# A graph attention layer on one core: VectorE makes 46 of the 128 mask compares of a wide pass, where it made 48 or 50

## The chip, the cores and the metric

The kernel runs on one core of one Trainium2 chip. The metric is the device time of one execution in microseconds (us), taken as the median of several runs. Under it lies one profiled execution, whose trace gives the start and the duration of every instruction on TensorE (PE), VectorE (DVE), ScalarE (ACT), GpSimd (POOL) and on the DMA queues.

## The reference

The layer has 8192 nodes and 4 heads of 32 features. The adjacency is dense storage of a sparse 0/1 matrix. Cut to what matters:

```python
h_prime = (x @ weight.T).reshape(n, heads, f_out)
alpha_src = jnp.sum(h_prime * att_src, axis=-1)
alpha_dst = jnp.sum(h_prime * att_dst, axis=-1)
C = alpha_src[None, :, :] + alpha_dst[:, None, :]
tau = adj_t * jnp.exp(jnp.maximum(0.2 * C, C))
att_weights = tau / jnp.sum(tau, axis=1, keepdims=True)
z = jnp.einsum('mnh,nhf->mhf', adj_t * att_weights, h_prime)
x = layernorm(x + z.reshape(n, heads * f_out) + bias)
```

Since exp(max(0.2 C, C)) is a product of a factor of the source and one of the target on either side of C = 0, a weight needs only the sign of C at each edge. So the kernel makes, for each head and source block, a 0/1 mask of C > 0, cuts it to the edges, and lets TensorE multiply masks with prepared value columns.

## The kernel before

**Passes, groups, compares.** The targets are cut into 7 chunks (`BLOCKS`: 6 blocks of 128, five times 10, and 8), and each chunk is done in two passes of two heads each, so there are 14 passes k = 0 to 13. Passes 0 and 1 are 768 targets wide, passes 2 to 11 are 1280 wide, 12 and 13 are 1024 wide. A pass goes over the 64 source blocks in 32 groups g of two blocks. A group has four compares (two blocks by two heads), each over 128 partitions and the width of the pass. So a pass has 128 compares. `dve_share(k, g)` says how many of the four VectorE makes (line 579, a `tensor_scalar` with is_gt); ScalarE makes the rest (line 507, an activation with a steep Sigmoid, saturating to 0 or 1). The two write different parts of the same mask slot.

**VectorE's other work.** When both engines have written group i, VectorE ands the four masks with the adjacency (`and_adj`, line 705). In split groups (`split(k, g)`: g = 1, 4, ..., 28 of passes from 2 on), it also makes the edges outside the mask with an xor (`xor_adj`, line 713), which TensorE waits for in that group. In program order its turn for group i is: compare of i, at the turn of a pass the halves below, xor of i-2, and of i-1.

**Ring.** There are `RING` = 6 mask slots. Both comparing engines wait before group i until TensorE has done group i-6 (`slot_free`).

**Turn of a pass.** The sums of a pass stand in all 8 banks of PSUM, and the next pass writes the same banks. TensorE's first matmuls of pass k wait for `bank_free`, bank pair by bank pair. To free them, ScalarE copies the low halves out (`copy_lows`, lines 515 and 518) and VectorE adds the other halves (`add_halves`, lines 725 and 728). Neither engine does this when the sums are ready: it stands at a fixed place in its program, in group `turn_group(k)` of the next pass, which is 2 for passes 2 and 3, 3 for the last pass, and 4 for the others. ScalarE does it after its first compare of that group, VectorE after its compares of that group. Below, "turn k" is this place at the start of pass k. GpSimd then weighs and adds the sums, divides, and in odd passes normalises (lines 326 to 340 and 459), beside VectorE's work.

**Queues.** GpSimd issues the adjacency loads and SyncE the loads of scores and values; what they wait for is counted in groups done.

Lines 107 to 136 hold the tables that set the order; lines 495 to 509 are ScalarE's compares of a group, and lines 689 to 715 VectorE's work on a group.

Of the kernel before, what the change touches and what calls it, by code (L numbers as in the profile page):

```python
# [21 lines left out]
def gat_kernel(nc, x, xT, adj, weight, weightT, att_src, att_dst, bias, out):  # L22
# [84 lines left out]
    def split(k, g):  # L107

        return k >= 2 and g % 3 == 1 and g < NG - 1
# [19 lines left out]
    def dve_share(k, g):  # L129

        if k == 0:
            return 2 if g < EARLY else 1
        if k == 1:
            return 2 if g % 2 == 0 and g != 4 or g % 8 == 5 else 1

        return 1 if split(k, g) or g in ((5, 12, 20, 30) if k % 2 else (5, 9, 14, 18, 20, 30)) else 2

    with ExitStack() as ctx:
        def sb(name, shape, dt):
# [154 lines left out]
        def compares(k, g):  # L294

            order = [(h, t) for t in range(G) for h in range(HP)]
            n = dve_share(k, g)
            return order[:n], order[n:]
# [647 lines left out]
```

## Time and profile before

| | us |
|---|---|
| median of 3 runs | 1449.01 |
| lowest and highest run | 1446.92 and 1450.05 |
| profiled execution, device time | 1448.55 |
| its span, first to last instruction | 1446.7 |
| VectorE busy | 1416.1 (98%) |
| TensorE busy | 1357.7 (94%) |
| ScalarE busy | 1344.7 (93%) |
| GpSimd busy | 429.5 (30%) |

The profiled execution's own time exceeds its span by 1448.55 - 1446.7 = 1.85 us. It lies 0.46 us under the median, so a difference that is worked out on its trace can be read against the median directly. Three engines are all over 90% busy, so the averages alone don't say which of them sets the time; the waits at the turns do.

### The profile page before, as it was taken

What the parts mean: (1) busy time and instruction counts of PE and PEld (TensorE: products, weight loads), DVE (VectorE), ACT (ScalarE), POOL (GpSimd) and SP (SyncE); (2) the same over time, 40 slices, a digit from 0 to 9 for tenths busy, and PEclk for the clock granted to TensorE, in tenths of its full rate; (3) what the DMA queues carried; (4) which work ended last, traced back from release to release, by engine and by line L of the source; (5) the groups of instructions that cost most, each with busy time, mean ns of one, the idle gap of its engine ahead of it and who ended that gap; (6) DMA issues with size and microseconds to landing.
All of it is one profiled execution on the core that took longest, in us unless ns stands there. A gap on an engine that the chain in (4) does not pass through costs nothing.

```text
span 1446.7 us, 59890 instructions
## 1 busy us (share of the span) xinstructions
PE 1357.7 (94%) x27934; PEld 1347.0 (93%) x27934; DVE 1416.1 (98%) x1640; ACT 1344.7 (93%) x1216; POOL 429.5 (30%) x244
## 2 busy tenths in 40 slices
PE   6877999989989989999989999989999989999996
PEld 6877999989989989999989999989999989999996
DVE  6999989999999999999999999999999999999998
ACT  4899999989989989999989999989999989899993
POOL 1101121722122752021842012922023921036410
PEclk8899999999999999999999999999999999999999
DMA  9994999456879357889367888278877167775200
GB/s 194 180 209 110 161 135 144 94 130 62 79 95 136 86 137 68 72 122 135 83 124 72 82 114 134 71 133 75 103 100 122 61 119 64 87 122 105 80 3 17
DMA packets 91073, 152.56 MB, mean 105 GB/s; under 512 B 3772, under 2 KB 78152, under 8 KB 90824
## 3 DMA queue, kind: packets, MB, share of 16 engines
q0 software_dynamic: 59136, 67.12, 51.4%
q1 hardware_dynamic: 31376, 80.75, 15.7%
q8 instruction: 219, 3.59, 1.0%
q10 hardware_dynamic: 312, 0.86, 0.2%
q14 instruction: 30, 0.25, 0.0%
HBM read 332.73 MB, written 17.31 MB: 242 GB/s over the span
## 4 chain that ended last, share of the span: by engine, by line
PE 61%; DVE 15%; ACT 12%; issue 6%; DMA 4%; SPq 0%; POOLq 0%; DVEq 0%; POOL 0%
PE psum L879 38%; PE psum L883 13%; ACT masks_raw L507 12%; PE psum L888 10%; DVE masks_raw L579 7%; DVE masks_raw L705 5%; DMA vals_dram<-vals 4%; DVE flat L713 1%; PE psum L848 1%; DVE bn L736 0%; DVE adj L617 0%; DVE flat L663 0%; DMA vals<-in_xT_dram 0%; ACT stage L515 0%; DVE mv L741 0%
## 5 line engine op out<-in xcount | busy, mean ns | idle before, releaser
L879 PE MATMUL psum<-vals,masks_raw 128*128 128x132 f16 (+1 forms) x16384 | 1330.3, 213 | 69.1 <-DVE masks_raw L705 28.9
L507 ACT ACTIVATE masks_raw<-drow,s_steep 128x1280 fp8e4<-128x1280 f32 (+2 forms) x1115 | 1301.1, 1256 | 58.6 <-PE psum L888 39.7
L879 PEld LDWEIGHTS psum<-vals,masks_raw 128*128 128x128 fp8e4 x16384 | 1178.2, 97 | 77.1 <-issue 54.0
L883 PE MATMUL psum<-vals,adj 128*128 128x132 f16 x4992 | 903.1, 222 | 1.3 <-issue 1.3
L705 DVE TENSOR_TENSOR masks_raw<-masks_raw,adj 128x2560 uint16<-128x2560 uint16 (+2 forms) x448 | 634.9, 1418 | 0.7 <-issue 0.7
L579 DVE TENSOR_SCALAR masks_raw<-drow,s_neg 128x1280 fp8e4<-128x1280 f32 (+2 forms) x677 | 573.5, 874 | 2.0 <-PE psum L883 1.5
L883 PEld LDWEIGHTS psum<-vals,adj 128*128 128x128 fp8e4 x4992 | 485.0, 97 | 2.1 <-issue 2.1
L888 PE MATMUL psum<-vals,flat 128*128 128x66 f16 x4640 | 297.1, 193 | 2.9 <-issue 2.7
L888 PEld LDWEIGHTS psum<-vals,flat 128*128 128x128 fp8e4 x4640 | 283.5, 97 | 3.3 <-issue 3.2
L413 POOL DMA_DIRECT2D adj<-in_adj_dram x112 | 95.5, 854 | 586.7 <-PE psum L888 452.2
L459 POOL TENSOR_SCALAR x_res<-x_res,mv,rstd 128x128 f32<-128x128 f32 x56 | 188.6, 3379 | 0.6
L888 PE MATMUL psum<-vals,adj 128*128 128x66 f16 x1760 | 175.7, 193 | 0.0
L713 DVE TENSOR_TENSOR flat<-masks_raw,adj 128x2560 uint16<-128x2560 uint16 (+1 forms) x120 | 172.7, 1439 | 0.0
L888 PEld LDWEIGHTS psum<-vals,adj 128*128 128x128 fp8e4 x1760 | 136.9, 97 | 0.1
L326 POOL TENSOR_TENSOR stage<-stage,flat_w 128x660 f32<-128x660 f32 (+2 forms) x13 | 31.4, 2419 | 153.8 <-DVE stage L725 153.8
L334 POOL TENSOR_TENSOR stage<-stage,den_inv 128x640 f32<-128x640 f32 (+2 forms) x13 | 23.8, 1827 | 142.4 <-DVE den_inv L732 142.4
L419 POOL TENSOR_SCALAR rstd<-mv 128x10 f32<-128x10 f32 (+2 forms) x8 | 15.7, 1967 | 125.4 <-DVE mv L741 125.4
L515 ACT ACTIVATE stage<-psum 128x264 f32<-128x264 f32 x54 | 21.1, 390 | 24.5 <-PE psum L883 21.7
L725 DVE TENSOR_TENSOR stage<-stage,psum 128x264 f32<-128x264 f32 x54 | 21.7, 420 | 10.9 <-ACT stage L515 8.8
L340 POOL TENSOR_TENSOR x_res<-x_res,stage 128x640 f32<-128x640 f32 (+2 forms) x13 | 28.7, 2206 | 1.9
L484 ACT ACTIVATE vals<-flat 128x1056 f16<-128x1056 f32 (+2 forms) x18 | 18.2, 1012 | 7.2 <-DVE flat L663 7.2
L421 POOL TENSOR_TENSOR rstd<-rstd,half 128x10 f32<-128x10 f32 (+2 forms) x8 | 24.3, 3032 | 0.7
(68 smaller groups left out, 187.5 us busy)
## 6 DMA issues: line engine op xcount, KB each, us to landing
adj<-in_adj_dram POOLq DMA_DIRECT2D x80, 640.0 KB, 12.0
vals<-vals_dram SPq DMA_DIRECT2D x48, 792.0 KB, 6.5
drow<-dst_scores_dram SPq DMA_DIRECT2D x10, 1280.0 KB, 8.4
vals_dram<-vals SPq DMA_DIRECT2D x16, 792.0 KB, 7.0
adj<-in_adj_dram POOLq DMA_DIRECT2D x16, 512.0 KB, 8.4
adj<-in_adj_dram POOLq DMA_DIRECT2D x16, 384.0 KB, 25.9
vals<-in_xT_dram SPq DMA_DIRECT2D x8, 512.0 KB, 7.3
x_res<-in_x_dram SPq DMA_DIRECT2D x5, 640.0 KB, 4.7
```

The lines of the kernel that those rows point to most:

```text
L326: return engine.tensor_tensor(branch(js, 1), branch(js, 1), f.to_broadcast([P, js.stop - js.start, HP, W]), ALU.mult)
L340: return engine.tensor_tensor(xv, xv, branch(js, 0)[:, :, :, 0:FO], ALU.add)
L413: pool.dma_start(adj8[:, u * UNIT * G:(u + 1) * UNIT * G, 0:P * BLOCKS[c]], adj_u[u][:, :, b * P:(b + BLOCKS[c]) * P]).then_inc(adj_loaded ...
L421: nc.gpsimd.tensor_tensor(rstd[:, js], rstd[:, js], half[:, js], ALU.pow).then_inc(rstd_ready, 1)
L459: last = nc.gpsimd.tensor_scalar(x_res[:, j], x_res[:, j], mv[:, j, 0:1], rstd[:, j], ALU.subtract, ALU.mult)
L507: last = nc.scalar.activation(masks[:, i % RING, h, t, 0:width(k)], d[:, h], ACT.Sigmoid, scale=STEEP, bias=s_steep[:, n, hh:hh + 1], satu ...
L579: return nc.vector.tensor_scalar(masks[:, (NG * k + g) % RING, h, t, 0:width(k)], scores_row(k)[:, h], s_neg[:, n, hh:hh + 1], None, ALU.i ...
L705: nc.vector.tensor_tensor(m, m, group_adj(i), ALU.bitwise_and).then_inc(masks_ready, 1)
L713: nc.vector.tensor_tensor(flat16[:, splits_before(i) % RZ, :, :, 0:m16], masks16[:, i % RING, :, :, 0:m16], group_adj(i), ALU.bitwise_xor) ...
L879: nc.tensor.matmul(psum[:, bank, o:o + w], masks[:, i % RING, h, t, js], vals[:, n, h, 0:w], start=n == 0 and o == 0, stop=False, skip_gro ...
L883: return nc.tensor.matmul(o, adj8[:, n, js], vals[:, n, :, VA:VT], start=False, stop=n == NT - 1, skip_group_check=True)
L888: last = nc.tensor.matmul(psum[:, bank, o + VQ:o + VA], edges, vals[:, n, h, VA:VT], start=False, stop=n == NT - 1, skip_group_check=True)
```

## The change

In every pass from the third on, the list of non-split groups in which VectorE makes only one of four compares is replaced by another one. Before, there were 4 such groups in an odd pass and 6 in an even one; now there are 8 in both. With the 10 split groups, in which VectorE makes one as before, its compares in a pass go from 50 (odd) and 48 (even) to 46: 128 minus the three or two of ScalarE in each group. ScalarE's go from 78 and 80 to 82. Over the ten wide passes 30 compares change engine, and over passes 12 and 13 six.

```diff
-        return 1 if split(k, g) or g in ((5, 12, 20, 30) if k % 2 else (5, 9, 14, 18, 20, 30)) else 2
+        return 1 if split(k, g) or g in (3, 5, 9, 15, 18, 20, 27, 30) else 2
```

In an odd pass ScalarE so gets a compare more in groups 3, 9, 15, 18 and 27 and one fewer in group 12; in an even pass one more in groups 3, 15 and 27 and one fewer in group 14. TensorE, GpSimd and SyncE have the same instructions in the same order as before.

VectorE, at turn 2: L725 are the last halves of pass 1, L705 the and of group 1, L579 the compares of group 3, L713 the xor of group 1, which TensorE waits for.

```order
@@ -249,5 +249,5 @@
 L725 TENSOR_TENSOR stage<-stage,psum 128x264 x3
 L705 TENSOR_TENSOR masks_raw<-masks_raw,adj 128x2560
-L579 TENSOR_SCALAR masks_raw<-drow,s_neg 128x1280 x2
+L579 TENSOR_SCALAR masks_raw<-drow,s_neg 128x1280
 L713 TENSOR_TENSOR flat<-masks_raw,adj 128x2560
 L705 TENSOR_TENSOR masks_raw<-masks_raw,adj 128x2560
```

Between the and of group 1 and its xor there now stands one compare instead of two. Turn 3 has the same change.

ScalarE, from turn 4 to turn 6: L515 and L518 are copies of low halves, L507 the compares between two turns.

```order
@@ -59,5 +65,5 @@
 L518 ACTIVATE stage<-psum 128x132
 L515 ACTIVATE stage<-psum 128x264 x2
-L507 ACTIVATE masks_raw<-drow,s_steep 128x1280 x80
+L507 ACTIVATE masks_raw<-drow,s_steep 128x1280 x82
 L515 ACTIVATE stage<-psum 128x264
 L518 ACTIVATE stage<-psum 128x132
@@ -65,5 +71,5 @@
 L518 ACTIVATE stage<-psum 128x132
 L515 ACTIVATE stage<-psum 128x264 x2
-L507 ACTIVATE masks_raw<-drow,s_steep 128x1280 x78
+L507 ACTIVATE masks_raw<-drow,s_steep 128x1280 x82
 L515 ACTIVATE stage<-psum 128x264
 L518 ACTIVATE stage<-psum 128x132
```

ScalarE has 82 compares between any two turns there, where it had 80 and 78 in alternation; what else it does is the same.

## Rows read from the trace of the kernel before

**Rows 1.** The page, part 1: busy us, share of the span, instructions.

```profile
PE 1357.7 (94%) x27934; PEld 1347.0 (93%) x27934; DVE 1416.1 (98%) x1640; ACT 1344.7 (93%) x1216; POOL 429.5 (30%) x244
```

**Rows 2.** Waits of all engines: waiter, releaser, us in total, times, longest.

```profile
ACT masks_raw L507 <- PE psum L888: 39.7, 46, 3.5
...
PE psum L879 <- DVE stage L728: 24.0, 7, 4.8
ACT stage L515 <- PE psum L883: 21.7, 23, 8.7
```

**Rows 3.** Timeline at turn 9: start, us, engine, line, shape, count [idle before].

```profile
942.34 0.39 ACT L515 ACTIVATE stage<-psum 128x264 f32<-128x264 f32 x1
...
947.59 0.87 DVE L579 TENSOR_SCALAR masks_raw<-drow,s_neg 128x1280 fp8e4<-128x1280 f32 x1
948.38 0.42 DVE L725 TENSOR_TENSOR stage<-stage,psum 128x264 f32<-128x264 f32 x1
...
949.15 0.33 PE L879 MATMUL psum<-vals,masks_raw 128*128 128x132 f16 x2 [4.81 <-DVE stage L728]
```

**Rows 4.** Timeline at turns 10 and 8.

```profile
1053.67 0.41 DVE L725 TENSOR_TENSOR stage<-stage,psum 128x264 f32<-128x264 f32 x1
...
1054.43 0.27 PE L879 MATMUL psum<-vals,masks_raw 128*128 128x132 f16 x2 [1.91 <-DVE stage L728]
...
842.31 0.27 PE L879 MATMUL psum<-vals,masks_raw 128*128 128x132 f16 x2 [0.85 <-DVE stage L728]
```

**Rows 5.** Windows turn 3 to 13: us, PE, PEld, DVE, ACT, POOL busy, clock, DMA, GB/s.

```profile
302.80:410.70 107.90, 103.75 (x2213) 103.38 (x2211) 107.03 (x100) 105.14 (x89) 18.65 (x14) 0.97 0.78 103
410.70:518.00 107.30, 102.63 (x2212) 102.31 (x2210) 107.30 (x119) 102.61 (x87) 53.34 (x22) 0.98 0.59 95
518.00:628.30 110.30, 104.35 (x2210) 103.59 (x2208) 110.00 (x104) 100.80 (x84) 19.16 (x15) 0.97 0.82 104
628.30:730.90 102.60, 102.00 (x2223) 101.52 (x2221) 102.19 (x113) 102.05 (x86) 52.72 (x22) 1.00 0.60 98
730.90:839.50 108.60, 102.72 (x2202) 101.91 (x2200) 108.60 (x104) 100.40 (x86) 19.20 (x15) 0.98 0.81 106
839.50:942.30 102.80, 101.52 (x2210) 100.81 (x2208) 102.80 (x114) 102.22 (x86) 51.94 (x22) 1.00 0.59 98
942.30:1050.50 108.20, 102.69 (x2212) 102.39 (x2210) 108.20 (x103) 100.53 (x84) 19.93 (x15) 0.98 0.80 106
1050.50:1155.40 104.90, 102.88 (x2212) 102.46 (x2210) 104.90 (x116) 102.59 (x87) 53.01 (x22) 0.98 0.59 96
1155.40:1262.90 107.50, 102.62 (x2211) 102.23 (x2209) 107.50 (x103) 98.50 (x84) 18.94 (x15) 0.98 0.70 91
1262.90:1347.30 84.40, 81.68 (x1699) 80.52 (x1697) 84.40 (x112) 82.98 (x84) 42.74 (x22) 1.00 0.61 107
```

**Rows 6.** Compares by line and form: count, busy us, mean ns, idle before.

```profile
L507 ACT ACTIVATE masks_raw<-drow,s_steep 128x1280 fp8e4<-128x1280 f32 x790 | 996.2, 1350 | 37.2 <-PE psum L888 36.9
L507 ACT ACTIVATE masks_raw<-drow,s_steep 128x1024 fp8e4<-128x1024 f32 x158 | 165.1, 1135 | 3.0 <-PE psum L888 2.8 <-PE psum L883 0.2
...
L579 DVE TENSOR_SCALAR masks_raw<-drow,s_neg 128x1280 fp8e4<-128x1280 f32 x490 | 443.2, 932 | 1.0 <-PE psum L883 0.7 <-PE psum L888 0.3
...
L579 DVE TENSOR_SCALAR masks_raw<-drow,s_neg 128x1024 fp8e4<-128x1024 f32 x98 | 75.6, 799 | 0.0
```

**Rows 7.** Timeline at turn 3.

```profile
302.81 0.39 ACT L515 ACTIVATE stage<-psum 128x264 f32<-128x264 f32 x1 [3.25 <-PE psum L883]
...
307.01 3.81 DVE L579 TENSOR_SCALAR masks_raw<-drow,s_neg 128x1280 fp8e4<-128x1280 f32 x2
...
312.38 0.27 PE L879 MATMUL psum<-vals,masks_raw 128*128 128x66 f16 x2 [4.01 <-DVE flat L713]
```

**Rows 8.** Timeline at the end.

```profile
1419.78 3.21 ACT L507 ACTIVATE masks_raw<-drow,s_steep 128x1024 fp8e4<-128x1024 f32 x3
...
1427.28 2.35 DVE L705 TENSOR_TENSOR masks_raw<-masks_raw,adj 128x2048 uint16<-128x2048 uint16 x2
```

## The prediction

> **What bounds the kernel now.** I read the page's busy shares first: VectorE 98%, TensorE 94%, ScalarE 93% [rows 1]. Then the waits, to see who waits for whom. TensorE waits 24.0 us in 7 pauses for VectorE's line 728, the adding of the halves; ScalarE waits 39.7 us in 46 pauses for TensorE at its compares, and 21.7 us at its copies [rows 2]. VectorE is in no large row. So VectorE never rests, TensorE loses time to it at the turns, and ScalarE has rests.
>
> Turn 9 shows the mechanism [rows 3]. ScalarE starts its copies at 942.34 without a wait before them. VectorE is still at a compare at 947.59 and starts its adds at 948.38, six microseconds after the copies began. TensorE starts pass 9 at 949.15 after 4.81 us of idling. At turn 10 the adds start at 1053.67 and TensorE has lost 1.91 us; at turn 8 it lost 0.85 us, which is about what a turn costs when nobody is late [rows 4].
>
> The windows from one turn's first copy to the next turn's say the same for whole passes [rows 5]. From turn 3 to turn 13 they run 1044.5 us (302.8 to 1347.3). Summing the ten rows' columns: VectorE busy 1042.9, TensorE 1006.8, ScalarE 997.8. In passes 7 to 10 VectorE's busy time equals the length of each window. The bound there is VectorE. ScalarE is full in even windows too (102.22 of 102.80) and rests in odd ones (100.40 of 108.60).
>
> **What each moved compare costs.** In wide passes ScalarE's compares take 996.2 / 790 = 1.26 us each and VectorE's 443.2 / 490 = 0.90 us; in the 1024 wide passes 165.1 / 158 = 1.045 and 75.6 / 98 = 0.77 [rows 6]. VectorE's 0.90 holds some compares drawn out beside GpSimd, as the two that took 3.81 us [rows 7]; two undisturbed ones would take less, so 0.90 is the upper end. I take it, since it decides nothing below.
>
> **The sum from turn 3 to turn 13.** Odd passes move 4 compares and even ones 2. Between the two turns that is 4 for pass 3, 8 for the four even passes 4 to 10, 16 for the four odd passes 5 to 11: 28 wide ones, and 2 narrow ones of pass 12. VectorE loses one more, of group 3 in pass 13, which stands before its adds.
> - VectorE: 1042.9 - 28 x 0.90 - 3 x 0.77 = 1015.4.
> - ScalarE: 997.8 + 28 x 1.26 + 2 x 1.045 = 997.8 + 35.3 + 2.1 = 1035.2.
> - TensorE: 1006.8 + ten turns at the undisturbed 0.8 = 1014.8.
>
> ScalarE becomes the longest, 1035.2 against the 1044.5 of now, a gain of 9.3 us, although VectorE is freed of 27.5. Of the 46.7 us in which ScalarE rests here (1044.5 - 997.8) the change fills 37.4. By parity: even windows go to about 102.2 + 2.5 = 104.7 and odd ones to 100.5 + 5.0 = 105.5.
>
> Can ScalarE run without rests? It waits for two things. One is the slot of six groups ago. Its long wait there comes in odd passes, because TensorE began them late; when TensorE starts a pass some 1.6 us after ScalarE's first copy (copy 0.7, add 0.8), not 6.8 us as at turn 9, the slot is free before ScalarE asks. The even passes show it: ScalarE nearly full, hardly any wait. The other is the sum of the last pass, which TensorE needs to have finished. With windows of 105 us and TensorE's 101.5 to 104, it has. If ScalarE is the last at the turns, TensorE waits there 1 to 3 us, and its clock may fall each time: granted 0.97 or 0.98 in windows with a pause, with 102.7 to 104.4 us busy, against 1.00 and 101.52 in the window after turn 8 [rows 5]. Even 103.5 + 0.8 stays under 104.7, so that costs nothing, but by little.
>
> **Weighed against a rule.** The rows show that moved work costs 1.26 where it saved 0.90, and that the receiver has 46.7 us of rest. The Trainium skill, "Perfetto Trace Analysis", section "Optimizing Scalar/DVE Operations", says that when DVE is saturated, offloading some work to Scalar may make sense. Read as the whole account, with the donor's side alone, it would give the second case below.
>
> **Turns 2 and 3.** Here the xor that TensorE waits for comes after one compare instead of two. At turn 3 the pair took 3.81 us and TensorE idled 4.01 [rows 7]; half of it, 1.9 us, goes, and nearly as much at turn 2. It is no separate gain: ScalarE, with two more compares in pass 2 (2.5 us), arrives at turn 3 at 299.56 + 2.5 = 302.1 where it now waits 3.25 us until 302.81. It keeps 0.7 us of it.
>
> **The end.** ScalarE reaches turn 13 at 302.1 + 1035.2 = 1337.3, where it was 1347.3. Its last compare ended at 1419.78 + 3.21 = 1422.99, 75.7 us after turn 13 [rows 8]. With four more of 1.045 that is 1337.3 + 75.7 + 4.2 = 1417.2. The last and takes 1.2 us more: 1418.4, where it ended at 1427.28 + 2.35 = 1429.6. Thus ScalarE's lead of 6.6 us at the end is spent as well. From the last and to the end of the span stood 1446.7 - 1429.6 = 17.1 us, TensorE's last two groups and the epilogue, unchanged: span 1435.5. With the 1.85 us around it 1437.4; I add 1 us for short waits of ScalarE that no row excludes: **1438.5**, 10 us or 0.7% under the profiled execution and the median alike.
>
> **Rivals.**
> - *Forecast: ScalarE takes over, without rests.* 1433 to 1444. For it: the even windows, where it runs full. 62%.
> - *The whole relief arrives.* VectorE is freed of 30 x 0.90 + 6 x 0.77 = 31.6 us, TensorE's sum allows 29.7: 1448.55 - 29.7 = 1419. ScalarE would have to do 1035 us of compares and copies in 1015, which rows 5 and 6 speak against; only a partial form is open. 6%.
> - *The relief is spent.* If ScalarE keeps about 1 us of waits in each pass, 1035.2 becomes 1045 and nothing is gained: 1446 to 1451. For it: two short waits of 0.3 to 0.5 us a pass are enough, and TensorE's margin is under 1 us if its clock falls at every turn. 18%.
> - *Slower: ScalarE's waits are the ring's, not VectorE's.* If of the 46.7 us only the long wait of each of four odd passes goes (4 x 3.5 = 14), 32.7 stay and the stretch takes 1035.2 + 32.7 = 1067.9, 23 us more: 1471. It decides against the change from 9.3 us of waits on. For it: ScalarE has 46 waits for slots, not only five [rows 2]. Against: most stand in passes that TensorE started late. 14%.
>
> That the change doesn't do what it says is out: the order of both engines shows 82 and 46.
>
> **How the numbers follow.** About 0.2%, or 2.9 us, is what a measurement of this kernel can tell from no change, so faster means under 1446.1. Faster: the first two cases and a quarter of the third, 0.62 + 0.06 + 0.04 = 0.72. The rest of the third is the same, 0.14; slower is the fourth, 0.14. The range 1428 to 1452 leaves out most of the second case (5%) and the fourth (13%).
>
> **What would show it.** Right: TensorE's waits for line 728 fall, VectorE gets waits for ScalarE's compares (at the ands) or copies in each pass, ScalarE is busy over 99% of the windows between turns, these run 104.5 to 106 in both parities, and turn 13 comes near 1337. If ScalarE is still the one that waits for slots in odd passes, or VectorE is still busy through whole windows of 107 to 108 us, the step that makes ScalarE the bound is wrong. If the windows run over 107 with ScalarE waiting, the fourth case holds.

## The result and the profile after

| | before | after |
|---|---|---|
| median | 1449.14 us (4 runs) | 1436.32 us (4 runs) |
| lowest and highest | 1446.92 and 1450.05 | 1431.42 and 1437.32 |
| ratio, 95% interval | | 0.9907 [0.9881, 0.9933] |
| profiled execution's span | 1446.7 us | 1435.4 us |
| mean granted clock of TensorE | 0.977 | 0.985 |

The changed kernel is 0.9% faster, and the whole interval lies below 1. The forecast was 1438.5 us, with a span of 1435.5.

The page of the changed kernel, part 1 (busy time) and the first line of part 4 (the chain that ended last, by engine):

```profile
PE 1346.3 (94%) x27934; PEld 1335.5 (93%) x27934; DVE 1390.7 (97%) x1604; ACT 1381.0 (96%) x1252; POOL 417.5 (29%) x244
...
ACT 49%; PE 39%; DMA 5%; DVE 4%; issue 2%; SPq 0%; POOLq 0%; DVEq 0%; POOL 0%; ACTq 0%
```

And the same line of part 4 of the kernel before:

```profile
PE 61%; DVE 15%; ACT 12%; issue 6%; DMA 4%; SPq 0%; POOLq 0%; DVEq 0%; POOL 0%
```

Against [rows 1] VectorE lost 25.4 us and ScalarE gained 36.3. In the chain, ScalarE goes from 12% to 49% and VectorE from 15% to 4%: the end now hangs mostly on ScalarE's compares.

The windows of the changed kernel from one turn's first copy to the next turn's, turn 3 to turn 13, with the columns of [rows 5]:

```profile
302.60:414.00 111.40, 104.95 (x2243) 104.24 (x2240) 108.41 (x100) 110.86 (x94) 16.86 (x14) 0.98 0.78 102
414.00:518.60 104.60, 102.37 (x2205) 102.11 (x2206) 104.07 (x114) 104.29 (x90) 51.20 (x22) 0.98 0.58 95
518.60:624.80 106.20, 101.73 (x2184) 100.92 (x2182) 104.23 (x97) 104.56 (x89) 16.78 (x14) 0.98 0.84 108
624.80:729.80 105.00, 103.06 (x2242) 102.54 (x2239) 104.14 (x114) 104.54 (x89) 53.44 (x22) 1.00 0.60 97
729.80:836.10 106.30, 101.48 (x2180) 100.80 (x2181) 104.07 (x97) 104.72 (x89) 17.17 (x14) 0.98 0.83 107
836.10:941.00 104.90, 103.01 (x2240) 102.45 (x2237) 104.13 (x114) 104.46 (x90) 53.42 (x22) 1.00 0.58 95
941.00:1045.80 104.80, 102.21 (x2196) 101.78 (x2197) 103.62 (x97) 104.38 (x90) 16.83 (x14) 0.98 0.84 110
1045.80:1150.00 104.20, 102.15 (x2223) 101.52 (x2220) 103.64 (x114) 104.20 (x90) 53.43 (x22) 1.00 0.58 96
1150.00:1254.40 104.40, 100.73 (x2178) 100.52 (x2179) 102.47 (x97) 102.36 (x90) 17.39 (x14) 0.98 0.71 93
1254.40:1338.80 84.40, 81.79 (x1713) 81.26 (x1711) 83.58 (x111) 83.88 (x85) 43.13 (x22) 1.00 0.60 107
```

The windows that begin at turns 6 and 7, 102.6 and 108.6 us before, have become 105.0 and 106.3. ScalarE is busy in 1028.3 of the 1036.2 us, VectorE in 1022.4, TensorE in 1003.5.

The waits of the changed kernel (waiter, releaser, us in total, times, longest):

```profile
PE psum L879 <- DVE stage L728: 16.1, 6, 4.2
ACT stage L515 <- PE psum L883: 10.8, 15, 3.0
DVE stage L725 <- ACT stage L518: 9.7, 6, 2.3
...
DVE stage L725 <- ACT stage L515: 8.9, 11, 3.0
...
PE psum L879 <- issue: 6.6, 10, 1.4
ACT masks_raw L507 <- PE psum L888: 5.4, 10, 1.2
...
PE psum L888 <- issue: 3.6, 4, 1.6
...
PE psum L883 <- issue: 3.0, 4, 1.1
```

Against [rows 2], ScalarE's waits for a slot fall from 39.7 us in 46 pauses to 5.4 in 10, and TensorE's for line 728 from 24.0 to 16.1. VectorE waits 18.6 us at its adds for ScalarE's copies. Part of that is old: before the change it was 10.7 us. In the stretch from turn 3 to turn 13 alone, its idle time before line 725 went from 2.6 us to 10.7.

Turns 9 and 10 of the changed kernel (start, duration, engine, line, then the idle time before):

```profile
941.00 0.38 ACT L515 ACTIVATE stage<-psum 128x264 f32<-128x264 f32 x1
...
941.64 0.87 DVE L579 TENSOR_SCALAR masks_raw<-drow,s_neg 128x1280 fp8e4<-128x1280 f32 x1
942.43 0.42 DVE L725 TENSOR_TENSOR stage<-stage,psum 128x264 f32<-128x264 f32 x1
...
943.20 0.28 PE L879 MATMUL psum<-vals,masks_raw 128*128 128x132 f16 x2 [2.52 <-DVE stage L728]
...
1045.79 0.38 ACT L515 ACTIVATE stage<-psum 128x264 f32<-128x264 f32 x1
...
1046.36 0.43 DVE L725 TENSOR_TENSOR stage<-stage,psum 128x264 f32<-128x264 f32 x1 [1.75 <-ACT stage L518]
...
1047.14 0.28 PE L879 MATMUL psum<-vals,masks_raw 128*128 128x132 f16 x2 [0.48 <-DVE stage L728]
```

At turn 9 VectorE starts its adds 1.43 us after ScalarE's first copy, where it was 6.04 us [rows 3]. At turn 10 it stands waiting for the copy and starts 0.57 us after it began. All the even turns from 4 to 12 look like turn 10, with waits of 1.1 to 2.0 us for the copy, and at the odd ones from 5 to 13 VectorE starts its adds 1.4 to 1.9 us after the first copy without a wait. So at the even turns ScalarE is the last, while at the odd ones VectorE still comes about 0.8 us later than it could: ScalarE took over, but not at every turn.

### The profile page after: what moved, and what is told of

It reads as the page before. It is cut to its first block, busy times and chain, and to the rows that moved or that the text cites. A ratio compares the mean times of both kernels' runs of the same rounds, so it can differ in the third digit from the quotient of the medians.

```text
span 1435.4 us, 59890 instructions
## 1 busy us (share of the span) xinstructions
PE 1346.3 (94%) x27934; PEld 1335.5 (93%) x27934; DVE 1390.7 (97%) x1604; ACT 1381.0 (96%) x1252; POOL 417.5 (29%) x244
## 4 chain that ended last, share of the span: by engine, by line
ACT 49%; PE 39%; DMA 5%; DVE 4%; issue 2%; SPq 0%; POOLq 0%; DVEq 0%; POOL 0%; ACTq 0%
ACT masks_raw L507 48%; PE psum L879 24%; PE psum L883 9%; PE psum L888 6%; DMA vals_dram<-vals 4%; DVE masks_raw L579 1%; DVE masks_raw L705 1%; ACT stage L515 1%; DVE flat L713 0%; DMA drow<-first_dst_scores_dram 0%; DMA first_dst_scores_dram<-drow 0%; DMA vals<-in_xT_dram 0%; DVE flat L663 0%; PE psum L848 0%; DVE bn L736 0%
## 5 line engine op out<-in xcount | busy, mean ns | idle before, releaser
L507 ACT ACTIVATE masks_raw<-drow,s_steep 128x1280 fp8e4<-128x1280 f32 (+2 forms) x1151 | 1340.7, 1262 | 23.9 <-DMA drow<-first_dst_scores_dram 17.8
L705 DVE TENSOR_TENSOR masks_raw<-masks_raw,adj 128x2560 uint16<-128x2560 uint16 (+2 forms) x448 | 634.1, 1416 | 4.3 <-issue 3.5
L579 DVE TENSOR_SCALAR masks_raw<-drow,s_neg 128x1280 fp8e4<-128x1280 f32 (+2 forms) x641 | 543.7, 872 | 5.6 <-PE psum L888 3.3
L459 POOL TENSOR_SCALAR x_res<-x_res,mv,rstd 128x128 f32<-128x128 f32 x56 | 182.9, 3278 | 0.6
L713 DVE TENSOR_TENSOR flat<-masks_raw,adj 128x2560 uint16<-128x2560 uint16 (+1 forms) x120 | 175.3, 1461 | 0.0
L725 DVE TENSOR_TENSOR stage<-stage,psum 128x264 f32<-128x264 f32 x54 | 21.9, 422 | 18.7 <-ACT stage L518 9.7
L515 ACT ACTIVATE stage<-psum 128x264 f32<-128x264 f32 x54 | 20.0, 387 | 11.5 <-PE psum L883 10.8
```

Of the source, the lines that this page charges most:

```text
L459: last = nc.gpsimd.tensor_scalar(x_res[:, j], x_res[:, j], mv[:, j, 0:1], rstd[:, j], ALU.subtract, ALU.mult)
L507: last = nc.scalar.activation(masks[:, i % RING, h, t, 0:width(k)], d[:, h], ACT.Sigmoid, scale=STEEP, bias=s_steep[:, n, hh:hh + 1], satu ...
L515: last = nc.scalar.activation(stage[:, js].rearrange("p j h s w -> p j (h s) w"), halves(js)[:, :, :, 1], ACT.Copy, scale=1.0 / LO)
L579: return nc.vector.tensor_scalar(masks[:, (NG * k + g) % RING, h, t, 0:width(k)], scores_row(k)[:, h], s_neg[:, n, hh:hh + 1], None, ALU.i ...
L705: nc.vector.tensor_tensor(m, m, group_adj(i), ALU.bitwise_and).then_inc(masks_ready, 1)
L713: nc.vector.tensor_tensor(flat16[:, splits_before(i) % RZ, :, :, 0:m16], masks16[:, i % RING, :, :, 0:m16], group_adj(i), ALU.bitwise_xor) ...
```

## Experiments

**Does each kernel have room for ScalarE and for VectorE?** Two spare compares of one engine in each pass from the third on, put into the kernel before and into the changed one. They write to a tile that is never read, and stand before the signal that the engine's part of the group is done, so they delay that signal as a compare in use would. The edit for ScalarE, after the last compare of groups 10 and 22 (VectorE's has the same place and form; the line that sets up the tile is left out here):

```diff
+                if k >= 2 and g in (10, 22):
+                    last = nc.scalar.activation(spare[:, 0:width(k)], d[:, h], ACT.Sigmoid,
+                                                scale=STEEP, bias=s_steep[:, n, hh:hh + 1], saturate=False)
                 last.then_inc(act_masks, 1)
```

The kernel before, with ScalarE's spare compares:

> The kernel before, with two more compares of ScalarE in every pass from the third on (groups 10 and 22), written to a spare tile that nobody reads: 20 wide ones of 1.26 us and 4 of 1.045 us, 29.4 us of work. Theory (before the change VectorE sets the time and ScalarE rests 46.7 us between turns 3 and 13): most of it fits into the rests; the time rises by 0 to 6 us, to 1449 to 1455. Rival (ScalarE's waits belong to the ring and are not to be filled): it rises by 20 to 29 us, to 1469 to 1478.

The changed kernel, with ScalarE's:

> The changed kernel with the same two spare compares of ScalarE in every pass from the third on, 29.4 us of work. Theory (ScalarE now sets the time without rests): the time rises by nearly all of it, 26 to 30 us, to 1462 to 1466. Rival (TensorE or VectorE still sets the time and ScalarE has rests): it rises by under 10 us.

The kernel before, with VectorE's:

> The kernel before, with two more compares of VectorE in every pass from the third on (groups 10 and 22), written to a spare tile that nobody reads: 20 wide ones of 0.80 to 0.90 us and 4 of 0.77, 19 to 21 us of work. Theory (VectorE sets the time): the time rises by all of it, to 1468 to 1471. Rival (the turns or TensorE set it): under 8 us more.

The changed kernel, with VectorE's:

> The changed kernel with the same two spare compares of VectorE, 19 to 21 us of work. Theory (ScalarE sets the time, VectorE has a slack of some 2 us in a pair of passes): the slack of some 10 us takes a part, the time rises by 8 to 13 us, to 1444 to 1450. Rival (VectorE still sets the time): it rises by 19 to 21 us, to 1455 to 1458.

| spare work | in the kernel before | in the changed kernel |
|---|---|---|
| ScalarE, 29.4 us | 1450.08 us, ratio 1.0010 [0.9997, 1.0022] | 1456.31 us, 1.0056 [1.0041, 1.0071] |
| VectorE, 19 to 21 us | 1464.43 us, 1.0110 [1.0095, 1.0125] | 1445.22 us, 0.9977 [0.9967, 0.9987] |

All ratios here and below are to the kernel before. Taken by ratios (differences x 1449 us), ScalarE's 29.4 us of spare work cost 1.4 us before and 21.6 after the change; VectorE's cost 15.9 before and 10.1 after. The intervals are some 2 us wide to either side for the two costs before, and some 4 us for the two after, which are differences of two ratios. The 1.4 us can't be told from nothing. The windows from turn 3 to turn 13 of the four, in the order of the expectations:

```profile
304.10:1350.20 1046.10, 1007.97 (x21591) 1001.51 (x21589) 1044.86 (x1081) 1019.28 (x872) 347.60 (x179) 0.99 0.69 100
```

```profile
305.20:1357.00 1051.80, 1008.82 (x21594) 1001.83 (x21591) 1024.99 (x1052) 1050.29 (x904) 340.16 (x180) 0.99 0.69 99
```

```profile
302.40:1360.20 1057.80, 1012.54 (x21571) 1006.38 (x21568) 1056.99 (x1099) 999.50 (x852) 340.47 (x180) 0.98 0.68 99
```

```profile
302.70:1347.40 1044.70, 1003.92 (x21572) 997.43 (x21570) 1036.58 (x1069) 1028.77 (x883) 337.81 (x180) 0.99 0.69 100
```

In the first, ScalarE's busy time (fifth number) grew by 21.5 us and the window by 1.6: before the change its rests could be filled, which is the premise of the whole forecast, and the rival that they belong to the ring falls. In the second ScalarE is busy 1050.3 of 1051.8 us; after the change ScalarE has little room. In the third VectorE is busy 1057.0 of 1057.8. The time rose by less than was expected in two of them, and both missed their range. In the changed kernel ScalarE's spare work cost 21.6 us instead of 26 to 30: of the 7.8 us that are missing to 29.4, 6.4 went into rests that the changed kernel still had (7.9 us there, 1.5 here), and in the stretch ScalarE's busy time rose by 22.0 us for work priced at 24.8. In the kernel before, VectorE's cost 15.9 us instead of 19 to 21. There too the price was too high: in the stretch VectorE's busy time rose by 14.1 us for 20 spare compares (1042.9 to 1057.0), 0.70 each, and the window by 13.3. And turn 3 came no later (302.4 us for 302.8), so the two spare compares of pass 2 cost nothing; VectorE waited 1.89 us there before.

The fourth shows VectorE with room for about half of its spare work, as the theory had it. It also says that the changed kernel has no single bound: VectorE's work still costs half of its length.

**Count or parity, and one step further.** The list of groups is all that differs. It is given for odd and for even passes:

```diff
 odd_only:   (3, 5, 9, 15, 18, 20, 27, 30) if k % 2 else (5, 9, 14, 18, 20, 30)
 even_only:  (5, 12, 20, 30) if k % 2 else (3, 5, 9, 15, 18, 20, 27, 30)
 place46:    (5, 9, 12, 14, 18, 20, 27, 30)
 ve44:       (3, 5, 9, 12, 15, 18, 20, 24, 27, 30)
```

Only the odd passes changed:

> Only the odd passes have the new list (46 compares on VectorE), the even ones the old (48). Theory by sums of a pair of windows: VectorE 106.8 + 102.2 = 209.0, ScalarE 102.2 + 105.5 = 207.7, so VectorE sets the even windows and ScalarE the odd ones, 209 to 212 us a pair against 212.1 before and 210.2 after: 1436 to 1444. Rival (ScalarE's sum alone sets the time): 207.7 a pair is the shortest of all, 1430 or under.

It took 1437.69 us, ratio 0.9928 [0.9911, 0.9944].

Only the even passes changed:

> Only the even passes have the new list (46), the odd ones the old (50). Theory: VectorE 105.2 + 105.4 = 210.6 a pair of windows against 212.1 before, 1.5 less in each of five pairs: 1439 to 1444. Rival (the gain comes from relief in the odd passes, whose turns are late): no change, 1448 to 1451.

It took 1442.09 us, ratio 0.9956 [0.9940, 0.9971].

The same count at other groups:

> The same count as the changed kernel, 46 in every pass, but the groups with one compare on VectorE are (5, 9, 12, 14, 18, 20, 27, 30) instead of (3, 5, 9, 15, 18, 20, 27, 30), so nothing is relieved between the and and the xor of group 1 at turns 2 and 3. Theory (the count decides): within 2 us of the changed kernel, 1435 to 1438. Rival (the places decide, group 3 first): a good part of the gain goes, 1441 or more.

It took 1437.90 us, ratio 0.9933 [0.9914, 0.9952].

Two compares more to ScalarE:

> Two compares more go to ScalarE: VectorE makes 44 in every pass from the third on (groups 12 and 24 added to the list), ScalarE 84. Theory (ScalarE sets the time): 20 x 1.26 + 4 x 1.045 = 29.4 us more than the changed kernel, 1464 to 1467. Rival (VectorE's load still matters most): faster than the changed kernel or the same.

It took 1456.62 us, ratio 1.0059 [1.0043, 1.0075].

By ratios, the odd passes alone bring 10.4 us, the even ones alone 6.4, both together 13.5. The parts add up to 16.8, more than the whole, as the theory wants it where a second engine becomes the bound; but the intervals of the three are too wide to show the difference of 3.3 us. Both parities gain, so the rival by which only the odd turns matter is out, and so is the one by which ScalarE's sum alone sets the time (1430 or under for the odd passes alone). No effect of the places within the pass is shown: 0.9933 against 0.9907, with intervals that overlap, which leaves room for a few microseconds. The last one settles the direction: 12 x 2 compares further, ScalarE's side costs 22.0 us, as its spare compares did (21.6), although VectorE has less to do than in any other kernel here. It missed its range of 1464 to 1467, mostly for the same reason as the spare compares: ScalarE's rests in the stretch went from 7.9 us to 2.2. The balance lies near 46, and it is steep on ScalarE's side.

**Can the balance be bettered?** Three other splits first, then one other order:

```diff
 e46_o47:    (3, 5, 9, 15, 20, 27, 30) if k % 2 else (3, 5, 9, 15, 18, 20, 27, 30)
 e45_o47:    (3, 5, 9, 15, 20, 27, 30) if k % 2 else (3, 5, 9, 12, 15, 18, 20, 27, 30)
 e46_o48:    (3, 9, 15, 20, 27, 30) if k % 2 else (3, 5, 9, 15, 18, 20, 27, 30)
```

> The changed kernel, but VectorE makes 47 compares in the odd passes (group 18 taken from the list), 46 in the even ones. Theory (the longer of two nearly equal engines sets each window, and in the odd windows that is ScalarE with 104.5 us of work against VectorE's 102.4): odd windows fall by up to 1.25 us, five or six of them, 1430 to 1434. Rival (ScalarE's time between turns is set elsewhere, by TensorE's 103 us and its turn): the same as the changed kernel, 1435 to 1438.

It took 1436.24 us, ratio 0.9905 [0.9889, 0.9922].

> VectorE makes 45 compares in the even passes (group 12 added to the list), 47 in the odd ones. The sums of a pair of windows: ScalarE 105.7 + 103.3 = 209.0, VectorE 104.8 + 103.2 = 208.0, the most even split of the work in both parities. Theory (sums of a pair decide, windows lend to each other over the ring): 1430 to 1434. Rival (each window by itself): the even windows grow by 1.25 us, 1436 to 1440.

It took 1435.98 us, ratio 0.9917 [0.9900, 0.9934].

> VectorE makes 46 compares in the even passes and 48 in the odd ones. Pair sums: VectorE 105.6 + 104.0 = 209.6, ScalarE 104.4 + 102.0 = 206.4. Theory: VectorE sets the time again, 209.6 a pair against 210.1 as measured in the changed kernel: 1434 to 1437. Rival (ScalarE's load alone decides): 1430 or under.

It took 1435.42 us, ratio 0.9905 [0.9891, 0.9920].

The first two were expected at 1430 to 1434 and missed it: the time stayed where the changed kernel is, as the rival of the first said. The third came out as its theory had it. These three ratios and the changed kernel's lie within 0.12% of each other, while the compares of an odd pass on VectorE vary from 46 to 48. There is a plateau. The stretch from turn 3 to turn 13 shows what bounds its far end: in the third split VectorE is busy in 1029.1 of 1032.1 us (99.7%) and ScalarE in 1016.3, so there VectorE sets the time again. In the first split neither engine is full (VectorE 1027.2 and ScalarE 1023.2 of 1036.3 us), and something else takes time. There, TensorE's pauses that the profile gives no releaser for are, in sum, the largest of all kernels here (its waits):

```profile
PE psum L879 <- issue: 9.5, 16, 1.7
...
PE psum L888 <- issue: 5.8, 9, 1.1
...
PE psum L883 <- issue: 2.4, 4, 1.3
```

That is 17.7 us, against 13.2 in the changed kernel, 7.5 in the kernel before and 7.3 in the second split. One of them, and ScalarE's compares around it:

```profile
786.66 0.23 PE L888 MATMUL psum<-vals,flat 128*128 128x66 f16 x2 [0.91 <-issue]
...
778.98 8.87 ACT L507 ACTIVATE masks_raw<-drow,s_steep 128x1280 fp8e4<-128x1280 f32 x7
788.38 6.37 ACT L507 ACTIVATE masks_raw<-drow,s_steep 128x1280 fp8e4<-128x1280 f32 x5 [0.54 <-PE psum L888]
```

TensorE stops for 0.91 us in the middle of a group; after that ScalarE waits 0.54 us for the slot. So such a pause can reach another engine. It need not: in the changed kernel TensorE stops for 1.62 us before 781.52, and ScalarE makes 28 compares in a row from 766.48 on, past that pause, without a rest, while VectorE waits 0.82 us for a slot before its compare at 787.00. Nor do the sums of these pauses order the kernels. The profiled spans are 1435.2 us with 17.7 us of pauses, 1435.4 with 13.2, 1431.3 with 7.3 and 1430.2 with 9.4 (the third split), which fits; but the same 46 compares at other groups have 1436.1 us with 10.1, more span than the changed kernel with fewer pauses. These are single executions. What makes the pauses, and whether they hold the first split back, stays open; a run that tells it apart wasn't made.

The other order leaves the split at 46 and moves VectorE's adds ahead of one compare:

```diff
+                if k >= 5 and k % 2 and g == turn_group(k):
+                    add_all_halves(k - 1)
                 compare(k, g)
-                if k and g == turn_group(k):
+                if k and g == turn_group(k) and not (k >= 5 and k % 2):
```

> The changed kernel, but at the turns of the odd passes from 5 on VectorE adds the halves before its compare of that group, not after it. VectorE's adds, 1.4 to 1.9 us behind ScalarE's first copy at these turns, then come 0.8 us earlier. Theory (ScalarE sets the time, VectorE's lateness at the odd turns is hidden): within 1.5 us of the changed kernel, 1434.8 to 1438. Rival (each late add is paid by TensorE and by all): five turns of 0.8 us, 1431 to 1433.

It took 1432.22 us, ratio 0.9895 [0.9880, 0.9911]. Turn 9 of this kernel:

```profile
937.26 0.39 ACT L515 ACTIVATE stage<-psum 128x264 f32<-128x264 f32 x1
...
937.86 0.42 DVE L725 TENSOR_TENSOR stage<-stage,psum 128x264 f32<-128x264 f32 x1
...
938.62 0.28 PE L880 MATMUL psum<-vals,masks_raw 128*128 128x132 f16 x2 [2.45 <-DVE stage L728]
```

and its window from turn 3 to turn 13:

```profile
301.30:1331.50 1030.20, 1000.95 (x21586) 995.03 (x21584) 1021.34 (x1051) 1027.08 (x884) 335.57 (x179) 0.99 0.70 102
```

VectorE's adds now start 0.60 us after the first copy instead of 1.43, and ScalarE's rests in the window fall from 7.9 us to 3.1; its waits for a slot fall from 5.4 us in 10 pauses to 1.2 in 3. The median lies on the rival's side (1431 to 1433 expected, against 1434.8 to 1438). But its mechanism is seen only in part: TensorE does not pay less at the turns (2.45 us at turn 9 for 2.52, and 15.7 us at line 728 in all for 16.1). And the ratio's interval overlaps that of the changed kernel, and this execution also had only 8.4 us of TensorE's unexplained pauses against 13.2. It is the best median of all kernels here; that it beats the changed one isn't shown.

## Why the prediction was right, step by step

- **VectorE bounds the kernel before: right.** 19 to 21 us of spare VectorE work cost 15.9 us, 29.4 us of ScalarE's cost 1.4.
- **ScalarE becomes the longest: right, but by little.** It is busy 99.2% of the stretch, VectorE 98.7%. At odd turns VectorE still comes last, by 0.8 us, and its spare work costs half of its length. Of the signs that were named, VectorE's waits for copies came at the even turns and not in each pass, ScalarE passed 99% in seven of the ten windows, and the eight windows between turns 4 and 12 run 104.2 to 106.3 us for 104.5 to 106.
- **ScalarE's price: the term was too large.** 997.8 was to become 1035.2 and became 1028.3; 37.4 us were priced and 30.4 came. The compares themselves cost what [rows 6] says: twelve in a row take 15.16 us in the changed kernel. What was wrong is the base, the busy time from which the sum starts. A compare after a rest takes its whole 1.35 us and one in a row 1.25, so each rest that goes saves 0.1 us; 36 fewer make an estimate of 3.6 us, and the compares' own busy time rose by 33.4 us, 4.0 under the price. The other 3.0 us are the copies: their busy time fell by 0.8, and 2.2 us more of copies and compares now overlap with the instruction before. The busy time of an engine that rests holds work that it doesn't need.

```profile
519.98 15.16 ACT L507 ACTIVATE masks_raw<-drow,s_steep 128x1280 fp8e4<-128x1280 f32 x12
```

- **ScalarE's rests: too small.** Within the stretch none was counted, beyond 1 us added at the end; 7.9 us were left. The two errors, -6.9 and +7.9, cancel, and the stretch came out at 1036.2 for 1035.2. So the sum hit by more luck than its 0.1 us suggests; the item on the end shows more of it.
- **VectorE's price: too large.** 0.90 us was taken and called the upper end, 27.5 us for 31 compares; VectorE's busy time fell by 20.5. Between the two turns the traces hold 29 fewer compares, not 31 (489 and 460; the turns fall at other places of VectorE's order), and line 579 alone fell by 24.5 us, 0.85 each. Of the 4.0 us between the two, 1.9 came back in the xors, and about 2 is overlap: an undisturbed wide compare takes 0.87 us, but the next instruction starts 0.79 us after the compare's start (942.43 and 941.64 above), so one compare less frees 0.79. The price decided nothing in the sum of ScalarE, but it made VectorE look freer (1015.4) than it is (1022.4), only 6 us under ScalarE.
- **Turns 2 and 3: the direction right, the size not.** One compare less before the xor was to shorten TensorE's pause at turn 3 by 1.9 us, from 4.01 [rows 7]. It is 3.27 now, 0.74 less, and the pause at turn 2 went from 2.76 to 2.02, also 0.74.

The changed kernel at turn 3, VectorE, then GpSimd, then TensorE:

```profile
305.42 1.48 DVE L705 TENSOR_TENSOR masks_raw<-masks_raw,adj 128x2560 uint16<-128x2560 uint16 x1
306.82 1.94 DVE L579 TENSOR_SCALAR masks_raw<-drow,s_neg 128x1280 fp8e4<-128x1280 f32 x1
308.69 2.61 DVE L713 TENSOR_TENSOR flat<-masks_raw,adj 128x2560 uint16<-128x2560 uint16 x1
...
305.59 2.50 POOL L326 TENSOR_TENSOR stage<-stage,flat_w 128x660 f32<-128x660 f32 x1 [13.58 <-DVE stage L725]
308.16 1.79 POOL L330 TENSOR_TENSOR stage<-stage 128x660 f32<-128x660 f32 x1
...
311.44 0.22 PE L879 MATMUL psum<-vals,masks_raw 128*128 128x66 f16 x2 [3.27 <-DVE flat L713]
```

GpSimd's two operations each hold up one operation of VectorE. The second used to hit the second compare (3.81 us for the pair); with that compare gone, it hits the xor, which takes 2.61 us instead of 1.48. At this turn the delay belongs to GpSimd's operations and moves to whatever VectorE does next. That agrees with the Trainium skill, "SBUF — State Buffer", section "Who interferes with whom": when VectorE is in its two-port mode, whoever issues first gets the shared ports for the whole instruction and the other blocks, and a VectorE instruction with two inputs in SBUF contends with a GpSimd instruction that reads SBUF. No row here shows the mode. The and, begun 0.17 us before GpSimd's first operation, took its usual 1.48 us; the compare begun during it took 1.94 us instead of 0.87. Over the whole stretch the means say the same: a wide compare takes 933 ns (409 of them) where it took 934 (437 of them), and a wide xor (90) 1502 ns where it took 1483. With 0.87 us for an undisturbed compare, an estimate from these means is 28.0 us of delay in the compares before, and 25.8 in the compares with 1.7 more in the xors after. It also says why 0.90 was no price for a compare: the delays in it stay when compares go.

- **What a turn costs TensorE: misread.** 0.85 us at turn 8 was taken for a turn at which nobody is late. VectorE was late there: it started its adds at 841.55, 2.08 us after ScalarE's first copy. At turn 6, where it started 0.60 us after, TensorE has no pause. In the changed kernel TensorE has none at turns 6, 8 and 12, 0.48 us at turn 10 and 3.28 at turn 4, with VectorE equally early at all five. So a turn has no fixed price for TensorE, and the 8 us that were added for ten turns rested on one turn. TensorE's sum was not the longest, so this decided nothing.
- **The end: right, with luck.** Last compare at 1417.3 for 1417.2 foreseen, last and at 1418.65 for 1418.4. But three errors cancel: ScalarE reached turn 3 at 302.6 instead of 302.1, took 1.0 us longer to turn 13 (1338.8 for 1337.3), and needed 78.5 us from there instead of 79.9. The added 1 us for waits, too, was not in the profiled execution. These are the rows, and the second shows the foreseen wait of VectorE for ScalarE:

```profile
1408.92 8.41 ACT L507 ACTIVATE masks_raw<-drow,s_steep 128x1024 fp8e4<-128x1024 f32 x8
```

```profile
1417.42 1.23 DVE L705 TENSOR_TENSOR masks_raw<-masks_raw,adj 128x2048 uint16<-128x2048 uint16 x1 [0.66 <-ACT masks_raw L507]
```

- **TensorE's clock: no cost seen.** In the last eight windows the granted clock is 0.98 and 1.00 in alternation, the lower where the pass began with a pause of TensorE of 2.0 to 4.2 us at the turn. TensorE was busy 1003.5 us of the stretch, 3.3 less than before and less than both other engines. No run sets the clock apart from the pauses.
- **The rivals.** The whole relief (1419) is out: the median is 1436.3, and spare work of ScalarE costs time. The slower case, by which ScalarE's waits would stay, is refuted twice, by the 5.4 us that were left of 39.7 and by the spare compares. The spent relief would have needed rests of 16.2 us in the stretch (1044.5 - 1028.3), and 7.9 were left.

## What to carry to other kernels

Where two engines share one kind of work, add up each engine's busy time between two points at which all must meet, put in the moved instructions at the receiver's own price, and forecast the longest sum; a faster engine at 98% may well hand work to a slower one that rests. Test it with spare work: what costs next to nothing before a change and most of its length after it (1.4 and 21.6 of 29.4 us here) names the new bound, and what costs half names an engine that is nearly as full. Past the balance most of the receiver's price is paid (22.0 of 29.4 us for 24 compares more), while on the giver's side there was a plateau of two compares in the odd passes, so stop at the giver's side of it.

## What was not expected of the hardware

- TensorE stops for up to 2.3 us at matmuls for which the profile shows no releaser, 7.3 to 17.7 us in all in an execution, at mostly different places in each kernel. With every engine nearly full some of these pauses reach another engine, and others don't. The cause is open.
- The time lost by VectorE beside GpSimd (1.1 us for each of the two operations at turn 3) didn't shrink with VectorE's own work; at turn 3 it moved to the next instruction.
- A wide ScalarE compare takes 1.35 us by itself and 1.25 from start to start in a row, so busy time depends on how often the engine rests.
